# State sums of a selective scan: the D*u term written into PSUM by ScalarE instead of by diagonal matmuls, with all queue places set anew

## The chip, the cores and the metric

One core of a Trainium2 chip runs the whole program. The metric is device time in microseconds (us); the kernel before has a median of 370.45 us over 3 runs (370.4 to 373.81).

## What is computed

The input x has 4 batches of 256 tokens of width 256, the context 4 batches of 256 tokens of width 128. Two layers follow each other, and each adds two things to x: a selective scan over the context, gated by the normed x, and a feed-forward network on the normed x. All is f32. Cut to what matters (per batch, 256 channels, 16 states per channel):

```python
xc    = causal_conv4(in_proj(ctx)); u = silu(xc + conv_b)
dt, Bm, Cm = split(x_proj(u)); delta = softplus(dt_proj(dt) + dt_b)
state = state * exp(delta * A) + (delta * u) * Bm      # step by step over 256 tokens
y     = sum_over_16_states(state * Cm) + D * u
x     = x + y * silu(layernorm(x))
x     = x + ffn(layernorm(x))     # layer 0: gated, hidden 1024; layer 1: 8 experts of 176, top 2
```

## The kernel before, in words

The work is cut into nine passes, one for each layer and batch in the order of `ORDER` (line 34). Passes 2, 3, 6, 7 and 8 are layer 1 (experts, `moe`); the last batch of layer 1 is split into two half-length passes, 7 (`FIRST`, 128 tokens) and 8 (`SECOND`, the other 128, whose scan starts from carried states). A pass has eight blocks: 2 channel halves h by 4 groups g, 72 blocks in all. A block is a tile of 128 partitions (32 channels by 4 states) by 4 x 256 columns.

A block goes through four engines. ScalarE writes the decays exp(delta*A) from `spread` into one of two PSUM tiles `hp` (`decay`, L846, two halves of two instructions). GpSimd writes (delta*u)*B into one of eight `ring` buffers (`times_b`, L1172). VectorE scans (`scan`, L978) and multiplies by C into the ring (`times_c`, L985), or GpSimd does the C product for the blocks in `C_ON_POOL` (L1185). TensorE then sums over states for a channel half of four blocks (`sum_half`, L636): it first multiplies u by a diagonal matrix of D (L644, start of the accumulation; `ddiag` is made by VectorE in `constants`, L1118), then adds 16 small matmuls with a selection matrix (L649), all into `yps`, a tile of one PSUM bank that holds both halves. VectorE multiplies by the gate (`gate_y`, L1002). `y_gated` counts these, and `sum_half` waits for the one before. `times_b` of block k waits until the sum that read its ring buffer is done.

After both halves: transpose of y (`turn_y`, L659), `add_y`, statistics, the power on GpSimd (`power`, L1198 to L1206), `ffn_norm` (ScalarE, L868), `turn_x` (PE, L669), `keep_xt` (ScalarE, L878). Then groups of hidden columns: `gate` and `up` matmuls (L695 dense, L700 experts), `tanh` (L893), `silu` (L1042), `hidden` on VectorE or GpSimd (L1192; `keep_up`, L902/L908, copies for GpSimd), for experts `turn_h` and `keep_h`, and `down` (L720, L731) with `add_down`. In expert passes `route`, `top2`, `route_exp` and `route_w` make the weights.

Ahead of the scans, five units (`UNITS`, line 36: layer, first batch, batches) are prepared: `conv` (L612), `conv_silu` (L765, or L773 and L776 with `conv_u` on VectorE for units 2 to 4), `project_x` (L623), `keep_x` (L783), `project_dt` (L633), and the chain to delta and delta*u (`val_chain`: VectorE for unit 0, GpSimd for the others, L502 to L521). The SyncE queue stores B and C rows, loads them replicated (`load_rep`) and spreads `val` over partitions (`fill`, L562), pass by pass; `fill` of a pass waits on `decayed` and `weighted` of the blocks that used the buffer before.

The order on each engine is written out by hand in the table `SLOT`: every step has a number, and each engine runs its steps in the order of these numbers. Block k is scanned at slot 8k and multiplied by C at 8k + 4 on VectorE; ScalarE's two decay halves stand at 8k - 8 and 8k - 4. A number is only a place in the queue of its engine, not a time. Three general PSUM banks (seven before slot -52 and after the last scan) are handed out in the order of the slots too.

```python
            for slot in SLOTS:
                k, part = divmod(slot // TICK + 2, 2)
                if slot % TICK == 0 and 0 <= k < NBLK:
                    decay(k, part)
```

Of the kernel before, what the change touches and what calls it, by code (L numbers as in the profile page):

```python
# [120 lines left out]
def silu_on_act(p):  # L121
# [14 lines left out]
    "make_a": (-144,),  # L136
    "constants": (-13,),
# [4 lines left out]
    "keep_x": (-127, -5, 55, 193, 308),  # L142
    "project_dt": (-75, -15, 45, 201, 291),
    "dt_abs": (-90, 19, 66, 204, 317),
    "dt_exp": (-87, 23, 73, 206, 319),
    "dt_more": (31, 31, 76, 206, 319),
    "dt_ln": (-77, 34, 94, 214, 322),
    "lost": (-52, -18, 84, 185, 317),
    "log": (-32, -17, 95, 192, 325),
    "delta": (-26, -5, 95, 200, 331),  # L150
    "delta_u": (-18, 12, 101, 211, 345),
    "times_b": (-122, -122, -58, -52, -49, -43, -39, 16, 23, 40, 45, 54, 69, 80, 92, 114, 121, 126, 126, 126, 130,
# [3 lines left out]
    "c_pool": (-46, -45, -45, -45, -45, 16, 16, 24, 24, 24, 24, 24, 24, 24, 115, 115, 133, 133, 139, 139, 139, 172,  # L156
# [3 lines left out]
    "sum_half": (25, 47, 116, 143, 185, 196, 233, 260, 269, 309, 354, 382, 425, 455, 474, 520, 570, 627),  # L160
    "gate_y": (38, 71, 116, 133, 185, 195, 237, 271, 316, 325, 353, 387, 440, 454, 497, 512, 624, 645),
    "gate_stats": (-137, -2, 159, 216, 416, 477),
    "gate_aggr": (-68, -2, 163, 221, 425, 478),
    "gate_power": (-136, -126, 156, 196, 404, 487),
    "gate_silu": (-76, -32, 181, 231, 437, 485),
    "turn_y": (62, 143, 201, 262, 323, 392, 455, 530, 633),
    "add_y": (72, 136, 195, 274, 331, 400, 457, 518, 662),
    "ffn_stats": (73, 137, 200, 276, 333, 405, 463, 523, 670),
    "ffn_aggr": (78, 138, 200, 278, 335, 406, 463, 524, 670),
    "ffn_power": (74, 127, 181, 275, 335, 400, 467, 554, 749),  # L170
    "ffn_norm": (81, 152, 207, 285, 347, 411, 469, 538, 736),
    "turn_x": (62, 150, 220, 267, 340, 400, 461, 555, 640),
    "keep_xt": (90, 157, 213, 289, 353, 413, 479, 550, 738),
    "route": (222, 272, 464, 582, 687),
    "top2": (221, 291, 477, 554, 770),
    "route_exp": (222, 291, 484, 565, 738),
    "route_w": (223, 292, 487, 588, 770),
    "gate": (66, 98, 110, 118, 152, 158, 177, 188, 223, 227, 232, 232, 238, 244, 246, 249, 273, 277, 281, 289, 294,
             302, 313, 334, 361, 361, 376, 384, 404, 409, 441, 443, 467, 467, 475, 482, 490, 512, 514, 531, 595, 606,
             613, 625, 647, 710, 722, 749),  # L180
    "tanh": (95, 102, 117, 118, 161, 162, 173, 185, 215, 222, 229, 241, 243, 251, 258, 262, 290, 293, 301, 312, 319,
             321, 326, 347, 362, 362, 381, 398, 416, 426, 448, 449, 484, 484, 487, 487, 494, 506, 512, 530, 614, 617,
             631, 677, 766, 777, 793, 805),
    "silu": (100, 114, 122, 130, 162, 162, 176, 188, 221, 226, 229, 240, 240, 249, 258, 275, 292, 293, 308, 309, 322,
             324, 329, 354, 364, 365, 387, 395, 421, 434, 449, 449, 480, 482, 489, 490, 497, 509, 512, 531, 605, 617,
             627, 628, 628, 628, 628, 628),
# [6 lines left out]
    "hidden": (103, 119, 125, 126, 164, 164, 177, 193, 198, 218, 218, 223, 247, 249, 264, 284, 285, 297, 306, 311,
               324, 325, 341, 359, 368, 385, 389, 392, 430, 434, 440, 458, 490, 490, 490, 494, 499, 510, 515, 603,
               612, 625, 717, 743, 802, 805, 807, 807),
    "turn_h": (240, 248, 258, 259, 261, 273, 308, 319, 323, 343, 368, 368, 485, 499, 523, 524, 547, 554, 631, 633,
               633, 751, 758, 762),
    "keep_h": (252, 259, 260, 271, 274, 291, 321, 326, 329, 361, 365, 371, 491, 501, 516, 525, 546, 554, 712, 714,
               716, 806, 810, 810),
    "down": (147, 149, 202, 219, 263, 292, 324, 385, 396, 399, 457, 457, 533, 587, 639, 791),  # L200
    "add_down": (153, 211, 283, 320, 345, 408, 415, 476, 541, 712, 724, 808),
# [98 lines left out]
def build(nc, x, ctx_t, in_proj_t, conv_w, params, dt_proj_t, w_gate_t, w_up_t, w_down_t,  # L300
# [4 lines left out]
    with ctx:  # L305
# [3 lines left out]
        def sem(name):  # L309
            return ctx.enter_context(nc.semaphore(name))  # L310
# [21 lines left out]
        ddiag = sb("ddiag", [P, 2 * HV, P])  # L332
# [46 lines left out]
        zeroed, wconv_made, a_exp, a_made, diag_made = (sem(n) for n in (  # L379
            "zeroed", "wconv_made", "a_exp", "a_made", "diag_made"))  # L380
# [209 lines left out]
        def _(pe):  # L590
# [142 lines left out]

            for slot in SLOTS:
# [24 lines left out]
        def _(act):  # L759
# [166 lines left out]
            for slot in SLOTS:  # L926
# [3 lines left out]
                for kind, p, *at in AT.get(slot, []):  # L930
# [34 lines left out]
        def _(dve):  # L965
# [196 lines left out]
        def _(pool):  # L1162
# [45 lines left out]

            nc.gpsimd.memset(half[:], -0.5).then_inc(half_set, 1)
# [74 lines left out]
```

## Time and profile before

| | |
|---|---|
| median of 3 runs | 370.45 us (370.4 to 373.81) |
| the profiled execution | 371.93 us, its span 370.1 us |
| mean granted TensorE clock | 0.963 of full speed |
| PE busy | 321.7 us (87% of the span) |
| PEld (weight loads, beside PE) | 220.1 us (59%) |
| DVE (VectorE) | 285.1 us (77%) |
| ACT (ScalarE) | 254.1 us (69%) |
| POOL (GpSimd) | 276.0 us (75%) |

The span runs from the first to the last instruction of one profiled execution; the time of an execution has some 1.8 us around it. Lines such as L644 are lines of the kernel. "a <- b" after an operation is output from inputs by the names of the tiles. A bracket behind a row gives how long its engine sat idle before it, and what ended that.

### The profile page before, as it was taken

What the parts mean: (1) busy time and instruction counts of PE and PEld (TensorE: products, weight loads), DVE (VectorE), ACT (ScalarE), POOL (GpSimd) and SP (SyncE); (2) the same over time, 40 slices, a digit from 0 to 9 for tenths busy, and PEclk for the clock granted to TensorE, in tenths of its full rate; (3) what the DMA queues carried; (4) which work ended last, traced back from release to release, by engine and by line L of the source; (5) the groups of instructions that cost most, each with busy time, mean ns of one, the idle gap of its engine ahead of it and who ended that gap; (6) DMA issues with size and microseconds to landing.
All of it is one profiled execution on the core that took longest, in us unless ns stands there. A gap on an engine that the chain in (4) does not pass through costs nothing.

```text
span 370.1 us, 5591 instructions
## 1 busy us (share of the span) xinstructions
PE 321.7 (87%) x1732; PEld 220.1 (59%) x1732; DVE 285.1 (77%) x405; ACT 254.1 (69%) x541; POOL 276.0 (75%) x212
## 2 busy tenths in 40 slices
PE   1839699459879999788999999999999999999996
PEld 1524233237667657345664667778777766786765
DVE  1182969989998967999989859899897869994230
ACT  2398997987655996987747786675495687653341
POOL 0108999999999999599877999999999455440201
PEclk9988789959999999999999999999999999999999
DMA  7259746964873622018524430455130113000000
GB/s 240 100 150 229 307 115 150 311 262 105 193 141 78 149 66 57 0 26 199 109 66 108 105 83 0 115 121 107 29 73 15 29 30 86 30 15 3 28 2 14
DMA packets 33438, 37.44 MB, mean 101 GB/s; under 512 B 3288, under 2 KB 31896, under 8 KB 32640
## 3 DMA queue, kind: packets, MB, share of 16 engines
q1 hardware_dynamic: 33120, 36.81, 38.2%
q8 instruction: 14, 0.23, 0.3%
q10 hardware_dynamic: 288, 0.26, 0.2%
q14 instruction: 16, 0.13, 0.1%
HBM read 18.97 MB, written 1.31 MB: 55 GB/s over the span
## 4 chain that ended last, share of the span: by engine, by line
PE 60%; POOL 19%; issue 7%; DVE 6%; ACT 3%; DMA 3%; SPq 1%; POOLq 0%; ACTq 0%; DVEq 0%
PE gen L700 13%; PE gen L695 12%; POOL ring L1172 10%; PE gen L731 9%; PE gen L720 7%; PE yps L649 5%; PE hp L700 3%; POOL ring L1185 3%; PE gen L612 2%; PE gen L711 2%; DMA hid<-in_proj_t 2%; POOL val L513 2%; POOL val L517 2%; PE hp L731 1%; PE yps L644 1%
## 5 line engine op out<-in xcount | busy, mean ns | idle before, releaser
L1172 POOL TENSOR_TENSOR ring<-spread,bcrep 128x1024 f32<-128x1024 f32 (+2 forms) x72 | 151.4, 2119 | 5.1 <-DMA spread<-val 5.1
L846 ACT ACTIVATE hp<-spread,par 128x256 f32<-128x256 f32 (+2 forms) x288 | 115.3, 442 | 21.2 <-DVE ring L985 15.5
L978 DVE TENSOR_TENSOR_SCAN hp<-hp,ring 128x1024 f32<-128x1024 f32 (+2 forms) x52 | 101.9, 1960 | 2.0 <-ACT hp L846 1.2
L700 PE MATMUL gen<-w,xnt 128*128 128x352 f32 x216 | 71.6, 470 | 5.5 <-DVE th L1042 2.4
L700 PEld LDWEIGHTS gen<-w,xnt 128*128 128x128 f32 x216 | 38.4, 190 | 30.8 <-DVE th L1042 6.3
L1192 POOL TENSOR_TENSOR hid<-th,upc 128x352 f32<-128x352 f32 (+1 forms) x25 | 26.2, 1054 | 39.0 <-ACT th L891 13.8
L985 DVE TENSOR_TENSOR ring<-hp,bcrep 128x1024 f32<-128x1024 f32 (+1 forms) x52 | 54.7, 1051 | 0.7
L978 DVE TENSOR_TENSOR_SCAN ring<-hp,ring 128x1024 f32<-128x1024 f32 x20 | 45.7, 2283 | 8.9 <-ACT hp L846 8.5
L1185 POOL TENSOR_TENSOR ring<-ring,bcrep 128x1024 f32<-128x1024 f32 x20 | 47.0, 2357 | 1.0 <-DVE ring L978 1.0
L612 PE MATMUL gen<-ctxt,hid 128*128 128x512 f32 (+1 forms) x72 | 33.8, 631 | 11.8 <-DVE hid L1108 8.2
L893 ACT ACTIVATE th<-gen 128x352 f32<-128x352 f32 (+1 forms) x42 | 21.4, 509 | 22.8 <-PE gen L700 13.2
L731 PE MATMUL gen<-w,hid 128*128 128x256 f32 x154 | 34.6, 381 | 0.1
L695 PE MATMUL gen<-xnt,wg 128*128 128x256 f32 x128 | 31.4, 397 | 3.1 <-ACT xnt L878 2.4
L720 PE MATMUL gen<-wd,hid 128*128 128x256 f32 x128 | 30.3, 396 | 3.2 <-POOL hid L1192 2.4
L612 PEld LDWEIGHTS gen<-ctxt,hid 128*128 128x128 f32 x72 | 16.8, 240 | 27.2 <-issue 25.8
L731 PEld LDWEIGHTS gen<-w,hid 128*128 128x128 f32 x154 | 28.9, 190 | 5.2 <-DVE hid L1057 0.8
L649 PE MATMUL yps<-ring,par 128*32 128x256 f32 (+1 forms) x576 | 31.4, 358 | 0.0
L695 PE MATMUL gen<-xnt,wu 128*128 128x256 f32 x128 | 30.3, 383 | 0.6 <-DVE th L1042 0.6
L1042 DVE SCALAR_TENSOR_TENSOR th<-th,gen 128x352 f32<-128x352 f32 (+1 forms) x42 | 24.1, 575 | 8.0 <-ACT th L893 7.9
L695 PEld LDWEIGHTS gen<-xnt,wg 128*128 128x128 f32 x128 | 24.8, 198 | 8.7 <-ACT xnt L878 3.3
L1198 POOL TENSOR_TENSOR ve<-mv,eps 128x2 f32<-128x2 f32 (+2 forms) x15 | 3.0, 198 | 35.8 <-DVE mv L1012 35.7
L720 PEld LDWEIGHTS gen<-wd,hid 128*128 128x128 f32 x128 | 25.1, 199 | 7.3 <-POOL hid L1192 2.8
(120 smaller groups left out, 419.9 us busy)
## 6 DMA issues: line engine op xcount, KB each, us to landing
spread<-val SPq DMA_DIRECT2D x112, 128.0 KB, 2.4
bcrep<-bc_rows SPq DMA_DIRECT2D x32, 256.0 KB, 6.6
w<-w_t SPq DMA_DIRECT2D x3, 1408.0 KB, 8.9
spread<-val SPq DMA_DIRECT2D x32, 64.0 KB, 2.0
xs<-x SPq DMA_DIRECT2D x2, 512.0 KB, 7.4
wg<-w_gate_t SPq DMA_DIRECT2D x1, 1024.0 KB, 5.3
wu<-w_up_t SPq DMA_DIRECT2D x1, 1024.0 KB, 7.2
wd<-w_down_t SPq DMA_DIRECT2D x1, 1024.0 KB, 9.4
```

The lines of the kernel that those rows point to most:

```text
L612: last = nc.tensor.matmul(ps[:, 0:L * nb], wconv[:, lay * HV + h, k, :], ctxt[:, b0:b0 + nb, k:k + L], start=(k == 0), stop=(k == DC - 1))
L649: last = nc.tensor.matmul(yps[GC * g:GC * (g + 1), h, 0:k], sely, states(ring[:, (NG * n + g) % NR], p, k)[:, m, :], start=False, stop=(m ...
L695: last = nc.tensor.matmul(ps[:, a * L:(a + 1) * L], w[:, k, (2 * j + a) * P:(2 * j + a + 1) * P], tokens(p)[:, k, :], start=(k == 0), stop ...
L700: last = nc.tensor.matmul(ps[:, 0:EC], tokens(p)[:, k, i * P:(i + 1) * P], w[:, k, EC * c:EC * (c + 1)], start=(k == 0), stop=(k == KX - 1))
L720: last = nc.tensor.matmul(ps[:, t * DX:(t + 1) * DX], hid[:, p % 2, k, t * P:(t + 1) * P], wd[:, k, :], start=(k == 0), stop=(k == HID // ...
L731: last = nc.tensor.matmul(ps[:, 0:DX], hidt[t][:, k, :], w2[:, k, :], start=(k == 0), stop=(k == NK - 1))
L846: ins = nc.scalar.activation(states(hp[k % 2][:], p, n)[:, m, :], spread[:, g, 0, h, 0:n], ACT.Exp, scale=aneg[:, a:a + 1])
L978: nc.vector.tensor_tensor_scan(by_b if c_on_pool(k) else tile, tile, by_b, 0.0, ALU.mult, ALU.add)\
L985: nc.vector.tensor_tensor(states(ring[:, k % NR], p, step_of(p)), states(hp[k % 2][:], p, n)[:, :, n - step_of(p):n], rows_bc(p, 1), ALU.m ...
L1172: ins = nc.gpsimd.tensor_tensor(to, spread[:, g, 1, h, 0:n].unsqueeze(1).to_broadcast([P, NM, n]), rows_bc(p, 0), ALU.mult)
L1185: nc.gpsimd.tensor_tensor(tile, tile, rows_bc(p, 1), ALU.mult)\
L1192: nc.gpsimd.tensor_tensor(hidden_cols(p, j), buffer(th, first_group(p) + j, p), buffer(upc, pool_groups(p, j) - 1, p), ALU.mult).then_inc( ...
```

## The change

ScalarE gets a step `seed_y(p)`: before the sums of a pass it writes D*u for both halves into `yps`, and the selection matmuls add to it. Two matmuls with zeros open the bank once at the start. The diagonal matmuls and `ddiag` go. `sum_half` waits for the seeds (`y_seeded`). The C product of block 50 (pass 6, its third) moves from GpSimd to VectorE. Every row of `SLOT` has new numbers; of these the lines are shown that are spoken of below (the two lines ahead of `ddiag` are the second lines of the row of `up`; pass 5 has its four numbers from 411 on before and from 410 on after).

```diff
-             (1, 0, 1, 0, 1, 1, 1, 0),
+             (1, 0, 0, 0, 1, 1, 1, 0),
...
-    "conv": (-151, -126, -73, -45, -33, -16, -7, 30, 39, 40),
-    "conv_silu": (-139, -127, -68, -61, 1, 15, 41, 52, 56, 64),
-    "conv_u": (7, 19, 45, 56, 58, 64),
-    "project_x": (-122, -37, 15, 194, 289),
...
+    "conv": (-135, -120, -114, -110, -69, -2, 32, 48, 59, 67),
+    "conv_silu": (-137, -125, -65, -46, -22, -13, 39, 50, 54, 62),
+    "conv_u": (-22, 9, 45, 52, 64, 68),
+    "project_x": (-116, -29, 68, 184, 288),
...
-    "times_b": (-122, -122, -58, -52, -49, -43, -39, 16, 23, 40, 45, 54, 69, 80, 92, 114, 121, 126, 126, 126, 130,
...
+    "times_b": (-87, -79, -74, -64, -62, -54, -52, -11, -7, 4, 34, 74, 74, 84, 88, 92, 124, 128, 131, 139, 150, 151,
...
-    "c_pool": (-46, -45, -45, -45, -45, 16, 16, 24, 24, 24, 24, 24, 24, 24, 115, 115, 133, 133, 139, 139, 139, 172,
...
+    "c_pool": (-53, -43, -43, -43, -43, -8, -8, 25, 25, 25, 25, 25, 25, 25, 117, 117, 144, 144, 155, 155, 155, 168,
...
+    "seed_y": (-59, 102, 154, 222, 278, 342, 420, 459, 551),
-    "sum_half": (25, 47, 116, 143, 185, 196, 233, 260, 269, 309, 354, 382, 425, 455, 474, 520, 570, 627),
-    "gate_y": (38, 71, 116, 133, 185, 195, 237, 271, 316, 325, 353, 387, 440, 454, 497, 512, 624, 645),
+    "sum_half": (51, 72, 86, 129, 174, 210, 235, 266, 281, 306, 337, 380, 412, 435, 487, 504, 592, 638),
+    "gate_y": (51, 75, 124, 128, 185, 197, 230, 265, 317, 332, 366, 381, 443, 451, 498, 518, 591, 699),
...
-    "hidden": (103, 119, 125, 126, 164, 164, 177, 193, 198, 218, 218, 223, 247, 249, 264, 284, 285, 297, 306, 311,
...
+    "hidden": (101, 118, 129, 132, 166, 175, 181, 190, 212, 225, 226, 228, 242, 252, 264, 292, 292, 296, 303, 311,
...
-           311, 320, 324, 356, 375, 375, 380, 411, 411, 435, 448, 469, 480, 483, 489, 503, 504, 523, 532, 617, 624,
...
+           311, 325, 359, 364, 370, 380, 410, 423, 427, 451, 484, 484, 490, 490, 499, 500, 515, 520, 605, 620, 620,
...
-        ddiag = sb("ddiag", [P, 2 * HV, P])
+        zeros = sb("zeros", [P, L])
...
             def sum_half(p, h):
-                lay, b = ORDER[p]
-                n = 2 * p + h
-                if n == 0:
-                    pe.wait_ge(diag_made, 1)
-                if n >= 1:
+                n, k = HV * p + h, step_of(p)
+                pe.wait_ge(y_seeded, HV * (p + 1))
+                if h:
                     pe.wait_ge(y_gated, n)
-                at, k = L * b + begin(p), step_of(p)
-                nc.tensor.matmul(yps[:, h, 0:k], ddiag[:, lay * HV + h, :], u[:, lay, h, at:at + k],
-                                 start=True, stop=False, skip_group_check=True)
                 wait_c(pe, NG * (n + 1) - 1)
...
+            pe.wait_ge(zeros_set, 1)
+            for h in range(HV):
+                last = nc.tensor.matmul(yps[:, h, :], zeros[:, 0:P], zeros[:], start=(h == 0), stop=(h == HV - 1),
+                                        skip_group_check=True)
+            last.then_inc(y_opened, 1)
...
+            def seed_y(p):
+                lay, b = ORDER[p]
+                at, k = L * b + begin(p), step_of(p)
+                act.wait_ge(y_opened, 1)
+                act.wait_ge(in_par, 16)
+                if p:
+                    act.wait_ge(y_gated, HV * p)
+                for h in range(HV):
+                    wait_read(act, ("conv", unit_of(p), h))
+                    nc.scalar.activation(yps[:, h, 0:k], u[:, lay, h, at:at + k], ACT.Copy, scale=chan[:, lay, h, 2:3])\
+                        .then_inc(y_seeded, 1)
...
             def constants():
-                for a in range(2 * HV):
-                    ins = nc.vector.tensor_scalar(ddiag[:, a, :], idn, chan[:, a // HV, a % HV, 2:3], None, ALU.mult)
-                ins.then_inc(diag_made, 1)
                 scale_taps(1)
...
+            nc.gpsimd.memset(zeros[:], 0.0).then_inc(zeros_set, 1)
```

## Rows read from the trace of the kernel before

**Rows 1.** The page: busy time by engine (part 1), and the chain's shares (part 4).
```profile
PE 321.7 (87%) x1732; PEld 220.1 (59%) x1732; DVE 285.1 (77%) x405; ACT 254.1 (69%) x541; POOL 276.0 (75%) x212
...
PE 60%; POOL 19%; issue 7%; DVE 6%; ACT 3%; DMA 3%; SPq 1%; POOLq 0%; ACTq 0%; DVEq 0%
```
**Rows 2.** Windows: start:end, length, busy us (instructions) per engine, clock, DMA share, GB/s.
```profile
30.00:107.00 77.00, 60.66 (x285) 33.60 (x284) 66.86 (x57) 62.09 (x125) 76.03 (x41) 0.88 0.72 203
107.00:180.00 73.00, 65.19 (x356) 43.54 (x357) 64.67 (x79) 58.69 (x119) 68.50 (x50) 0.98 0.36 84
180.00:341.00 161.00, 156.71 (x908) 114.56 (x909) 136.12 (x211) 106.60 (x256) 123.09 (x100) 1.00 0.28 63
```
**Rows 3.** The chain that ended last, in order of time: start us, us, what.
```profile
107.22 4.58 PE gen L720 x20
...
123.56 0.43 PE yps L644 x2
...
157.01 2.36 POOL val L513
...
325.39 0.22 PE yps L644 x2
```
**Rows 4.** Timeline, DVE and PE at the last scans: start us, us, instruction.
```profile
332.24 0.69 DVE L985 TENSOR_TENSOR ring<-hp,bcrep 128x512 f32<-128x512 f32 x1
...
341.32 0.38 PE L644 MATMUL yps<-u,ddiag 128*128 128x128 f32 x2
```
**Rows 5.** Timeline of ACT (decays) and of PE (first groups of pass 0).
```profile
84.64 1.66 ACT L846 ACTIVATE hp<-spread,par 128x256 f32<-128x256 f32 x4
...
304.89 0.66 ACT L846 ACTIVATE hp<-spread,par 128x128 f32<-128x128 f32 x2
...
79.75 3.40 PE L695 MATMUL gen<-xnt,wg 128*128 128x256 f32 x8 [0.96 <-ACT xnt L878]
82.98 1.89 PE L695 MATMUL gen<-xnt,wu 128*128 128x256 f32 x8
```
**Rows 6.** Timeline of ACT and DVE around the gate of pass 6.
```profile
283.73 0.65 ACT L846 ACTIVATE hp<-spread,par 128x128 f32<-128x128 f32 x2
...
284.54 0.42 DVE L1002 TENSOR_TENSOR sz<-yps,sz 128x256 f32<-128x256 f32 x1 [2.13 <-PE yps L649]
```
**Rows 7.** Timeline of POOL, PE, DVE and ACT in the first 42 us.
```profile
10.88 0.20 POOL L1198 TENSOR_TENSOR ve<-mv,eps 128x4 f32<-128x4 f32 x1 [9.98 <-DVE mv L1012]
...
30.23 11.59 POOL L1172 TENSOR_TENSOR ring<-spread,bcrep 128x1024 f32<-128x1024 f32 x5 [1.12 <-DMA spread<-val]
41.79 4.67 POOL L1185 TENSOR_TENSOR ring<-ring,bcrep 128x1024 f32<-128x1024 f32 x2
...
8.18 6.74 PE L612 MATMUL gen<-ctxt,hid 128*128 128x256 f32 x16 [8.18 <-DVE hid L1108]
...
28.34 1.90 PE L623 MATMUL gen<-u,par 128*40 128x256 f32 x4 [6.39 <-ACT u L765]
30.17 7.74 PE L612 MATMUL gen<-ctxt,hid 128*128 128x512 f32 x16
...
34.51 2.29 DVE L978 TENSOR_TENSOR_SCAN ring<-hp,ring 128x1024 f32<-128x1024 f32 x1 [7.21 <-ACT hp L846]
...
27.78 0.47 ACT L765 ACTIVATE u<-gen,par 128x256 f32<-128x256 f32 x1
...
35.21 0.67 ACT L773 ACTIVATE th<-gen,chanh 128x512 f32<-128x512 f32 x1
```
**Rows 8.** Timeline around `down(0)`, and groups by line: count | busy us, mean ns.
```profile
105.90 1.27 POOL L1192 TENSOR_TENSOR hid<-th,upc 128x512 f32<-128x512 f32 x1
...
112.28 0.60 ACT L878 ACTIVATE xnt<-gen 128x512 f32<-128x512 f32 x1 [0.95 <-PE gen L669]
...
L1172 POOL TENSOR_TENSOR ring<-spread,bcrep 128x1024 f32<-128x1024 f32 x56 | 131.0, 2358 | 1.1 <-DMA spread<-val 1.1
L985 DVE TENSOR_TENSOR ring<-hp,bcrep 128x1024 f32<-128x1024 f32 x36 | 43.7, 1214 | 0.4
```

More of the change, by code:

```diff
@@ L162 @@
[L162 to L186, printed above, removed]
@@ L193 @@
-    "hidden": (103, 119, 125, 126, 164, 164, 177, 193, 198, 218, 218, 223, 247, 249, 264, 284, 285, 297, 306, 311,
[L194 to L199, printed above, removed]
@@ L200 @@
-    "down": (147, 149, 202, 219, 263, 292, 324, 385, 396, 399, 457, 457, 533, 587, 639, 791),
-    "add_down": (153, 211, 283, 320, 345, 408, 415, 476, 541, 712, 724, 808),
+    "make_a": (-134,),
+    "constants": (-49,),
+    "conv": (-135, -120, -114, -110, -69, -2, 32, 48, 59, 67),
+    "conv_silu": (-137, -125, -65, -46, -22, -13, 39, 50, 54, 62),
+    "conv_u": (-22, 9, 45, 52, 64, 68),
+    "project_x": (-116, -29, 68, 184, 288),
+    "keep_x": (-116, -7, 63, 185, 308),
+    "project_dt": (-115, 20, 68, 210, 297),
@@ new lines @@
+    "dt_abs": (-116, -4, 69, 188, 313),
+    "dt_exp": (-116, 8, 73, 193, 313),
+    "dt_more": (19, 19, 77, 204, 314),
+    "dt_ln": (-111, 30, 92, 216, 335),
+    "lost": (-108, -49, 88, 206, 327),
+    "log": (-96, -22, 90, 212, 338),
+    "delta": (-89, -16, 91, 222, 352),
+    "delta_u": (-88, -14, 91, 224, 357),
+    "times_b": (-87, -79, -74, -64, -62, -54, -52, -11, -7, 4, 34, 74, 74, 84, 88, 92, 124, 128, 131, 139, 150, 151,
[3 rows of a table added]
+    "c_pool": (-53, -43, -43, -43, -43, -8, -8, 25, 25, 25, 25, 25, 25, 25, 117, 117, 144, 144, 155, 155, 155, 168,
[3 rows of a table added]
@@ new lines @@
+    "seed_y": (-59, 102, 154, 222, 278, 342, 420, 459, 551),
+    "sum_half": (51, 72, 86, 129, 174, 210, 235, 266, 281, 306, 337, 380, 412, 435, 487, 504, 592, 638),
+    "gate_y": (51, 75, 124, 128, 185, 197, 230, 265, 317, 332, 366, 381, 443, 451, 498, 518, 591, 699),
+    "gate_stats": (-112, -28, 157, 217, 420, 478),
+    "gate_aggr": (-111, -28, 170, 217, 425, 479),
+    "gate_power": (-120, -95, 163, 210, 444, 483),
+    "gate_silu": (-97, -45, 183, 228, 438, 486),
+    "turn_y": (72, 131, 212, 268, 315, 385, 453, 553, 662),
@@ new lines @@
+    "add_y": (78, 131, 198, 271, 334, 385, 459, 531, 717),
+    "ffn_stats": (78, 131, 198, 277, 340, 387, 462, 539, 749),
+    "ffn_aggr": (79, 132, 202, 279, 340, 394, 463, 555, 750),
+    "ffn_power": (82, 136, 191, 273, 346, 405, 473, 658, 781),
+    "ffn_norm": (80, 150, 210, 281, 350, 398, 469, 575, 685),
+    "turn_x": (79, 142, 213, 276, 340, 394, 475, 589, 676),
+    "keep_xt": (90, 152, 213, 285, 358, 415, 478, 590, 704),
+    "route": (227, 278, 476, 613, 712),
+    "top2": (218, 288, 478, 590, 750),
@@ new lines @@
+    "route_exp": (217, 293, 484, 610, 723),
+    "route_w": (220, 291, 483, 609, 750),
+    "gate": (82, 105, 114, 123, 154, 156, 169, 180, 213, 228, 230, 230, 241, 245, 249, 269, 278, 278, 287, 293, 299,
+             299, 311, 325, 346, 350, 372, 385, 407, 410, 433, 433, 480, 480, 487, 488, 498, 500, 500, 554, 607, 616,
+             618, 634, 723, 726, 737, 746),
+    "tanh": (93, 115, 125, 135, 167, 167, 173, 185, 216, 223, 229, 242, 243, 250, 254, 274, 291, 292, 300, 309, 320,
+             322, 334, 338, 364, 369, 383, 394, 417, 422, 449, 449, 484, 484, 488, 493, 501, 507, 512, 537, 590, 620,
+             654, 661, 714, 723, 729, 737),
@@ new lines @@
+    "silu": (101, 116, 124, 128, 163, 172, 177, 189, 218, 228, 235, 241, 241, 249, 259, 281, 288, 289, 300, 310, 326,
+             327, 332, 351, 366, 370, 381, 388, 423, 430, 450, 451, 479, 479, 490, 492, 507, 510, 521, 537, 627, 635,
+             674, 678, 678, 678, 678, 678),
+    "up": (83, 83, 107, 126, 158, 158, 169, 196, 224, 240, 240, 240, 243, 245, 252, 252, 283, 283, 286, 296, 310, 311,
+           311, 325, 359, 364, 370, 380, 410, 423, 427, 451, 484, 484, 490, 490, 499, 500, 515, 520, 605, 620, 620,
+           631, 739, 747, 748, 752),
@@ L202 @@
+    "turn_h": (243, 247, 249, 264, 270, 284, 305, 308, 316, 340, 344, 378, 492, 492, 523, 536, 557, 577, 639, 649,
+               656, 768, 768, 768),
+    "keep_h": (250, 252, 262, 271, 279, 294, 326, 331, 338, 361, 365, 381, 498, 503, 525, 527, 543, 550, 661, 661,
+               700, 748, 760, 800),
+    "down": (133, 134, 212, 212, 274, 297, 326, 385, 385, 404, 471, 472, 574, 577, 672, 773),
+    "add_down": (145, 215, 285, 317, 354, 403, 416, 476, 559, 660, 766, 814),
 }
@@ L378, in build @@
         half_made, sigm_step = sem("half_made"), sem("sigm_step")
-        zeroed, wconv_made, a_exp, a_made, diag_made = (sem(n) for n in (
-            "zeroed", "wconv_made", "a_exp", "a_made", "diag_made"))
+        zeroed, wconv_made, a_exp, a_made = (sem(n) for n in ("zeroed", "wconv_made", "a_exp", "a_made"))
+        zeros_set, y_opened, y_seeded = sem("zeros_set"), sem("y_opened"), sem("y_seeded")
         bank_full = [sem(f"bank_full{i}") for i in range(7)]
@@ L944, in _ @@
                         dt_more(p)
+                    elif kind == "seed_y":
+                        seed_y(p)
                     elif kind == "gate_silu":
```

22 lines of the change are left out of this document (5 added, 17 removed), and 12 rows, old and new, of the table SLOT.

## The prediction

> **What bounds the kernel now.** I read the chain of work that ended last first: PE has 60% of it, POOL 19% [rows 1]. Then one table of windows, cut where the chain changes hands [rows 2]. From 30 to 107 us the chain runs down POOL, which is busy 76.03 of 77 us. At 107.22 it passes to PE [rows 3]. From 107 to 180 us nothing is full (PE 65.19 of 73, DVE 64.67, POOL 68.50) and the chain still steps through POOL's `val` work. From 180 to 341 us PE is busy 156.71 of 161 us: only 4.3 us are empty, against 24.9 on DVE and 37.9 on POOL. Last I read where the scans end: the last C product of DVE ends at 332.93 us (332.24 + 0.69), yet PE reaches its last state sum only at 341.32 [rows 4]. So PE is 8.4 us behind the scans, and it alone sets the end.
>
> **The diagonal matmuls go.** Each state sum begins with a pair of L644. On the chain a full pair is worth 0.43 us, a half-length one 0.22 [rows 3]. All eighteen are 14 x 0.43 + 4 x 0.22 = 6.9 us of PE. What counts is what lies on the chain: nine full pairs (the first at 123.56) and then three short ones (the last at 325.39), 9 x 0.43 + 3 x 0.22 = 4.5 us. The others lie in stretches where PE waits for somebody. I take -4.5 (ends 0 and -6.9). The lag of 8.4 us is the cover for this: until PE has gained that much, the scans are not what is late next.
>
> **ScalarE's seeds come.** Two activations of 128x256 per pass for passes 0 to 6, of 128x128 for 7 and 8. The nearest rows are decays, which also go from SBUF to PSUM with a per-partition scale: four take 1.66 us, so a pair 0.83, and a half-length pair 0.66 [rows 5]. That is 7 x 0.83 + 2 x 0.66 = 7.1 us more on ACT, which is busy 106.6 of 161 us in the PE stretch [rows 2] and has 3% of the chain, 11 us, of its 254.1 busy [rows 1]. At that share, 7.1 x 11/254 gives +0.3, which I take (ends 0 and +7.1).
>
> The seed also waits. `seed_y(p)` needs the gate of the pass before (`gate_y(p-1, 1)`, on DVE), since both halves share one bank. Behind it in ACT's queue stand the decays, for which DVE's scans wait. And `sum_half(p, 0)` now waits for the seed. Against the old times the seeds of passes 2 to 6 and 8 come microseconds after their gate. Two places are tight. For p=1 the seed stands behind the decays of block 13, which ended at 84.64 + 1.66 = 86.3, so it ends near 87.2; PE, with three groups now ahead of it (79.75 + 3.2 + 2 x 1.9), is there near 86.7 and idles 0.5 us [rows 5]. That is hidden: PE waits for POOL's last hidden product of pass 0 anyway (below). For p=7 the seed stands between the two decay halves of block 58, and the gate it needs ended at 284.96, 1.2 us after the second half had begun (283.73) [rows 6]. But `sum_half(6, 1)` now goes ahead of `up(5, 3)`, some 1.9 us earlier, so I cost this at nothing; with that cover gone it is 1.2 us.
>
> **The start.** Gone are DVE's four `ddiag` products near 23.6 us; new are a memset of 128x256 on POOL and two opening matmuls on PE. POOL idles 9.98 us before its first work and PE 8.18 us [rows 7]; two pairs at 0.43 are 0.9 us, and the memset lies between a 128x4 operation (0.20) and a 128x1024 one (2.36) [rows 7, 8]. Both fit, cost 0. DVE's saving is hidden too, because POOL's first product waits for the DMA of `spread` (the 1.12 us before 30.23) [rows 7].
>
> ACT now does both halves of `conv_silu(2)` before the first decay. Along the queues: the last `conv_silu` of unit 1 (27.78) ends with the seed ahead of it near 29.1, `project_x(1)` takes 1.9, `conv(2, 1)` half of 7.74, which makes 34.9; a tanh of 0.67 and a copy as long, a `keep_x` and the decays of block 0 (0.83 each half) follow, so the first scan starts near 38.2 in place of 34.51 [rows 7, 5]. Later by 3.7 us, but POOL does not read a scan until its first C product, which stood at 41.79 and now has six B products (2.3 each) ahead of it instead of five, near 44.1. Cost 0, as POOL is the chain here; 3.7 with that cover gone.
>
> **The moves.** (a) `hidden(0, 3)` passes `times_b(19)` on POOL and comes one B product, 2.36 us [rows 8], earlier. The move at 107.22 to PE hangs on it [rows 3, 8]. But the next step for PE is `keep_xt(1)` on ACT (112.28), behind a decay, so about half gets through, 1.2 us, and the mixed stretch to 180 us may swallow it: I take -0.6 (ends 0 and -2.4). The fills that SP issues on `weighted` start with block 20, so block 19 being later holds no DMA. (b) The C product of block 50 goes from POOL (2.36) to DVE (1.21) [rows 8], near 258 us, where PE is the chain: 0 (ends -2.4 and +1.2). (c) All other moves reorder queues whose work is the same. What they can win after 180 us is PE's 4.3 empty microseconds; what they can lose is not bounded by a row, and the nearest is the 1.2 to 3.7 us of one stall above. I take 0. SP's own list is unchanged; its transfers move only with what they wait for.
>
> **Sum.** The profiled execution took 371.93 us (span 370.1, 1.8 around it): 371.93 - 4.5 + 0.3 - 0.6 = 367.1. It lay 1.5 us above the median of the runs, 370.45, so against that 365.6 us, a gain of 1.3%.
>
> **A rule that speaks against it.** The PE windows above say that PE is full [rows 2]. The Trainium skill, page Perfetto Trace Analysis, section Identifying the Most-Contended Engine, says in my words that busy time of matmuls is no measure of how near TensorE is to its limit, that the time of its weight loads is a better one, and that the engine with the highest occupancy should be improved first. By it, weight loads at 59% of the span (PEld [rows 1]) put PE behind DVE at 77%, and the change would take work from the wrong engine. This case's rows bear it out only before 180 us; whether it holds after that, the run decides. It is the first rival.
>
> **Rivals.** *One: PE's time is given back.* The scan ring (ACT, DVE, POOL) paces the kernel and PE only fills up behind it: a sum that starts 0.43 earlier then waits for its C products. For it: the chain is off PE between 146 and 166 us (157.01 is POOL's [rows 3]). Against it: PE's 4.3 empty us of 161, and the 8.4 us lag. Time: 370.45 + 0.3 = 370.8.
>
> *Two: the new places also empty PE's waits.* For it: several old waits come from order alone, and DVE and POOL have idle time after 180 us. All 4.3 us gone: 365.6 - 4.3 = 361.3.
>
> *Three, slower: ACT's queue stalls at the seeds.* PE runs behind the scans, so gates come late, and a seed that waits for a gate holds all decays behind it; DVE then lacks its next block, and PE's sums come later still. Price: the seeds' whole 7.1 us plus the 1.2 us of the one overlap seen, in each of passes 5 to 8, 4.8: 11.9. Time: 370.45 - 5.1 + 11.9 = 377.3. It decides the sign once seeds cost the scans more than 5.1 us. Against it: seven of the eight waits have microseconds to spare.
>
> **How the numbers follow.** A measurement of this kernel tells about 1% from no change, so faster means under 366.75 and slower over 374.15. The forecast has 0.50, with a range of its own of 363 to 368.4; rival one 0.20, two 0.19, three 0.11. Faster: 0.43 of the forecast's 0.50, all of rival two and 0.02 of one, 0.64. Slower: rival three, 0.11. The same: 0.25. The range runs from 358.9 (rival two with the diagonal pairs off the chain, another 2.4 us, counted as well) to 372.0 (rival one, with the p=7 stall of 1.2 us); what it leaves out is rival three and the far edge of two.
>
> **What would show it.** Right: PE's busy time near 315 us; ACT's near 261; the last C product still near 333 us and the last state sum 3 to 5 us earlier than 341.3; no ACT wait on DVE's `sz` of more than a microsecond; the first scan near 38 us with POOL still unbroken from 30 us. Wrong: a last C product as late as the end is early, ACT idle before `yps` rows, PE waiting for `yps` from ACT after 107 us, or new gaps on PE after 180 us that add up to 4 us or more.

## The result, and the profile after

The kernel after takes 368.86 us (median of 20 runs, 365.96 to 371.45), the kernel before 372.0 us (20 runs beside them): ratio 0.9916, 95% interval 0.9894 to 0.9938. That is 3.1 us (2.3 to 3.9). The working had summed 4.8 us, from 371.93 to 367.1, and had then taken off another 1.5 us because the first three runs of before lay low. The profiled execution of the kernel after took 371.45 us, the longest of the twenty; 2.85 us of it lie outside its span of 368.6.

The page of the kernel after, parts 1 and 4:

```profile
PE 322.0 (87%) x1700; PEld 217.1 (59%) x1700; DVE 287.1 (78%) x402; ACT 262.2 (71%) x561; POOL 273.8 (74%) x212
...
PE 23%; POOL 19%; issue 8%; DVE 4%; ACT 4%; POOLq 0%; ACTq 0%; DVEq 0%
```

The shares of the chain add up to 58% here and to 99% before [rows 1], so they are not compared. ScalarE grew by 8.1 us, where 7.1 were worked out. TensorE lost 32 matmuls and no busy time: 322.0 us where 315 was forecast [rows 1]. The same windows as before, and two cut finer (columns as in [rows 2]):

```profile
30.00:107.00 77.00, 58.85 (x278) 33.49 (x277) 66.92 (x57) 62.03 (x125) 75.56 (x45) 0.84 0.72 203
107.00:180.00 73.00, 62.88 (x341) 40.48 (x339) 65.33 (x79) 59.81 (x124) 68.36 (x46) 0.95 0.35 83
180.00:341.00 161.00, 157.14 (x928) 113.85 (x929) 139.73 (x217) 111.12 (x269) 122.35 (x101) 0.99 0.28 64
152.00:154.00 2.00, 0.00 (x0) 0.00 (x0) 1.86 (x8) 0.80 (x3) 0.60 (x1) 0.84 0.00 0
154.00:160.00 6.00, 5.00 (x28) 2.37 (x32) 3.99 (x4) 5.13 (x8) 4.88 (x3) 0.50 0.01 3
```

The column to read is the granted clock, the third from the end: 0.88, 0.98 and 1.00 before [rows 2], 0.84, 0.95 and 0.99 now. From 152 to 154 us TensorE does nothing, and from 154 to 160 us it has half its clock, the lower of its two levels (1.2 of 2.4 GHz). TensorE in that stretch (start, us, what, idle before):

```profile
147.36 0.95 PE L675 MATMUL gen<-par,xnt 128*128 128x8 f32 x8
...
150.34 1.45 PE L696 MATMUL gen<-w,xnt 128*128 128x352 f32 x4 [0.31 <-DVE th L1057]
155.00 2.72 PE L696 MATMUL gen<-w,xnt 128*128 128x352 f32 x4 [3.21 <-ACT upc L921]
157.65 3.15 PE L645 MATMUL yps<-ring,par 128*32 128x256 f32 x32
```

This is the start of pass 2, the first with experts. The first expert groups now stand ahead of the routing (147.36), so the routing's weights come late: `keep_up(2, 0)` on ScalarE needs them before it can empty a PSUM bank, and TensorE waits 3.21 us for that bank. Then four matmuls take 2.72 us instead of 1.45, and a state sum 3.15 instead of 1.93. The chain of ScalarE behind that wait:

```profile
154.25 0.71 ACT L921 ACTIVATE upc<-gen,wtok 128x176 f32<-128x176 f32 x2 [1.45 <-DVE wtok L1116]
```

There is a second such stretch at 191 to 194 us (not in the second profile of this kernel, "after again" below), and the sum at 68.01 us took 3.60. Where the saved busy time went can be estimated from these rows: 1.3 + 1.2 us at 155, 1.6 us at 190 (eight matmuls in 4.17 us, 2.61 at full clock), 1.7 us at 68, and 2.1 us for the opening matmuls. Without these 7.9 us TensorE would stand at 314; the kernel before has, from 107 us on, one such stretch in its 321.7, of 1.7 us at 137 us.

At the end of the scans (DVE, then PE):

```profile
328.63 0.69 DVE L1000 TENSOR_TENSOR ring<-hp,bcrep 128x512 f32<-128x512 f32 x1
...
339.22 1.08 PE L645 MATMUL yps<-ring,par 128*32 128x128 f32 x32
```

The scans end 3.6 us earlier and the last state sum begins 2.1 us earlier than before [rows 4]. TensorE's lag grew from 8.4 to 9.9 us. The forecast's signs were a last C product still near 333 us, which did not come, and a last state sum 3 to 5 us earlier. In a second profile of the same kernel (after again, mean clock 0.953 instead of 0.949) the scans end at 327.13 us and the last state sum begins at 337.04, 4.3 us earlier than before, with the same lag.

The 20 executions split by their mean clock: 14 at 0.949 to 0.954 with a median of 369.2 us, 6 at 0.962 or 0.963 with 366.8 us.

### The profile page after: what moved, and what is told of

It is laid out like the page before. It is cut to its first block, busy times and chain, and to the rows that moved or that the text cites. A ratio compares the mean times of both kernels' runs of the same rounds, so it can differ in the third digit from the quotient of the medians.

```text
span 368.6 us, 5571 instructions
## 1 busy us (share of the span) xinstructions
PE 322.0 (87%) x1700; PEld 217.1 (59%) x1700; DVE 287.1 (78%) x402; ACT 262.2 (71%) x561; POOL 273.8 (74%) x212
## 4 chain that ended last, share of the span: by engine, by line
PE 23%; POOL 19%; issue 8%; DVE 4%; ACT 4%; POOLq 0%; ACTq 0%; DVEq 0%
POOL ring L1184 9%; PE gen L696 8%; PE gen L727 4%; POOL ring L1197 4%; PE hp L696 3%; POOL hid L1204 3%; PE yps L645 2%; PE gen L716 2%; DVE ring L993 1%; ACT upc L921 1%; ACT hp L847 1%; POOL rstd L1213 1%; POOL val L508 1%; POOL val L503 1%; POOL val L518 1%
## 5 line engine op out<-in xcount | busy, mean ns | idle before, releaser
L993 DVE TENSOR_TENSOR_SCAN hp<-hp,ring 128x1024 f32<-128x1024 f32 (+2 forms) x53 | 104.3, 1968 | 3.5 <-POOL ring L1184 2.0
L696 PE MATMUL gen<-w,xnt 128*128 128x352 f32 x216 | 74.1, 484 | 6.5 <-ACT upc L921 4.1
L993 DVE TENSOR_TENSOR_SCAN ring<-hp,ring 128x1024 f32<-128x1024 f32 x19 | 43.3, 2282 | 3.9 <-ACT hp L847 3.9
L1197 POOL TENSOR_TENSOR ring<-ring,bcrep 128x1024 f32<-128x1024 f32 x19 | 44.7, 2356 | 0.0
L613 PE MATMUL gen<-ctxt,hid 128*128 128x512 f32 (+1 forms) x64 | 31.7, 658 | 12.9 <-DVE hid L1123 7.7
L727 PE MATMUL gen<-w,hid 128*128 128x256 f32 x176 | 39.9, 381 | 0.1
L645 PE MATMUL yps<-ring,par 128*32 128x256 f32 (+1 forms) x576 | 34.4, 382 | 2.4 <-POOL ring L1197 1.7
L727 PEld LDWEIGHTS gen<-w,hid 128*128 128x128 f32 x176 | 32.7, 190 | 6.3 <-ACT hid L931 1.0
L645 PEld LDWEIGHTS yps<-ring,par 128*32 128x32 f32 x576 | 18.5, 116 | 18.8 <-issue 13.5
L691 PEld LDWEIGHTS gen<-xnt,wu 128*128 128x128 f32 x128 | 24.6, 196 | 7.3 <-issue 2.4
```

The source lines that it names most:

```text
L613: last = nc.tensor.matmul(ps[:, 0:L * nb], wconv[:, lay * HV + h, k, :], ctxt[:, b0:b0 + nb, k:k + L], start=(k == 0), stop=(k == DC - 1))
L691: last = nc.tensor.matmul(ps[:, a * L:(a + 1) * L], w[:, k, (2 * j + a) * P:(2 * j + a + 1) * P], tokens(p)[:, k, :], start=(k == 0), stop ...
L696: last = nc.tensor.matmul(ps[:, 0:EC], tokens(p)[:, k, i * P:(i + 1) * P], w[:, k, EC * c:EC * (c + 1)], start=(k == 0), stop=(k == KX - 1))
L727: last = nc.tensor.matmul(ps[:, 0:DX], hidt[t][:, k, :], w2[:, k, :], start=(k == 0), stop=(k == NK - 1))
L993: nc.vector.tensor_tensor_scan(by_b if c_on_pool(k) else tile, tile, by_b, 0.0, ALU.mult, ALU.add)\
L1197: nc.gpsimd.tensor_tensor(tile, tile, rows_bc(p, 1), ALU.mult)\
```

## The experiments

Sixteen runs, each timed in five rounds beside the kernel before. The three theories of the expectations are told in the first of them. Where microseconds are given for a ratio, they are its distance from 1 times 372.

| kernel | median us (runs) | ratio to before, 95% |
|---|---|---|
| after (first set) | 368.86 (20) | 0.9916 (0.9894 to 0.9938) |
| after again | 369.21 (12) | 0.9940 (0.9910 to 0.9969) |
| seeds only, old places | 369.77 (12) | 0.9951 (0.9921 to 0.9981) |
| seeds only, gap filled | 369.29 (12) | 0.9941 (0.9917 to 0.9965) |
| places only, diagonal matmuls kept | 370.41 (12) | 0.9956 (0.9916 to 0.9995) |
| places only, stall filled | 368.63 (12) | 0.9938 (0.9909 to 0.9967) |
| no D*u, old places | 367.79 (8) | 0.9902 (0.9868 to 0.9936) |
| no D*u, new places | 368.3 (6) | 0.9899 (0.9855 to 0.9942) |
| diagonal matmuls twice | 375.68 (6) | 1.0119 (1.0078 to 1.0160) |
| hidden product ahead, alone | 371.39 (12) | 0.9995 (0.9969 to 1.0022) |
| after, stall filled | 366.22 (6) | 0.9852 (0.9815 to 0.9889) |
| after, stall filled, again | 366.65 (6) | 0.9885 (0.9853 to 0.9917) |
| after, stall filled, tail changed | 366.92 (11) | 0.9892 (0.9859 to 0.9926) |
| after, stall filled, seeds twice | 367.2 (6) | 0.9895 (0.9852 to 0.9938) |
| after, tail changed | 367.74 (10) | 0.9891 (0.9860 to 0.9922) |
| after, routing first | 367.35 (8) | 0.9912 (0.9878 to 0.9946) |
| after, routing first, gate silu later | 375.25 (11) | 1.0083 (1.0056 to 1.0109) |

**The parts alone.** The seeds at the old places: the kernel after with the `SLOT` and `C_ON_POOL` of before, and one row more.

```diff
+    "seed_y": (-30, 100, 156, 218, 276, 340, 408, 462, 530),
```

> The seeds in place of the diagonal matmuls, with every other step at the places of the kernel before (and the C product of block 50 on GpSimd). The whole change gained 3.1 us of 372.0. Theory one (the prices were right, the new places gave part of it back): this gains the 4.2 us that the sum gave to the diagonal matmuls and the seeds, ratio near 0.989. Theory two (the scans or GpSimd pace the kernel and TensorE's time is worth little): 0 to 1 us, ratio 0.997 to 1.000. Theory three (the seeds hold ScalarE's decays up): slower than before, ratio over 1.00, with ScalarE idle before its seeds or DVE idle before scans.

Measured: 1.8 us less (0.7 to 2.9), between the theories. The new places alone are the kernel before with the `SLOT` of after (without `seed_y`) and its `C_ON_POOL`.

> The places of the kernel after (and the C product of block 50 on VectorE), with the diagonal matmuls as before and no seeds. Theory one: slower than before by 1 us or about the same, ratio 1.000 to 1.004, with the TensorE stall near 155 us and the two table loads near 350 us as in the kernel after. Theory two: the gain of the change is that of its places, so this gains 2 to 3 us, ratio 0.992 to 0.995. Theory three: the places gain more than 3 us by themselves, ratio under 0.992, and the seeds take some of it away.

Measured: 1.6 us less (0.2 to 3.1), where the forecast gave the moves 0.6. So theory one's "no gain from the places" falls, if narrowly, and by these two medians each half of the change has about half of the gain. Next, TensorE's time by itself, once taken away and once doubled:

```diff
-                nc.tensor.matmul(yps[:, h, 0:k], ddiag[:, lay * HV + h, :], u[:, lay, h, at:at + k],
-                                 start=True, stop=False, skip_group_check=True)
...
-                                                start=False, stop=(m == NM - 1), skip_group_check=True)
+                                                start=(m == 0), stop=(m == NM - 1), skip_group_check=True)
```

> The kernel before without its diagonal matmuls and without anything in their place: D*u is left out of the sums. It prices TensorE's 6.9 us alone, with no work added to ScalarE. Theory one: a gain of 4.5 us, ratio near 0.988, and TensorE's busy time near 315 us. Theory two: a gain of 0 to 1 us, and idle TensorE time grows by what its busy time loses. Theory three: 4.5 us or more here, and the difference to the seeds at the same places is what they cost ScalarE, over 2 us.

```diff
+                for _ in range(2):
+                    nc.tensor.matmul(yps[:, h, 0:k], ddiag[:, lay * HV + h, :], u[:, lay, h, at:at + k],
+                                     start=True, stop=False, skip_group_check=True)
```

> The kernel before with every pair of diagonal matmuls done twice (the second overwrites the first, the result is the same): 6.9 us more on TensorE. Theory one: the price per pair holds in this direction too, 4.5 us or a little more slower, ratio 1.012 to 1.018. Theory two: under 1.5 us, ratio under 1.004. Theory three says nothing of it.

Measured: 3.6 us less (2.4 to 4.9) and 4.4 us more (2.9 to 6.0). Both intervals hold the 4.5 of the working; theory two falls. The end of the scans in the kernel without D*u (DVE, then PE):

```profile
328.28 0.69 DVE L983 TENSOR_TENSOR ring<-hp,bcrep 128x512 f32<-128x512 f32 x1
337.24 1.08 PE L647 MATMUL yps<-ring,par 128*32 128x128 f32 x32
```

The last state sum begins 4.1 us ahead of the kernel before [rows 4], and the scans end 4.0 us ahead of it, though only TensorE's work was changed. The same two places in other profiles (us; a sum with diagonal matmuls begins with them):

| kernel | last C product ends | last state sum begins | lag | from there to the end of the span |
|---|---|---|---|---|
| before | 332.93 | 341.32 | 8.4 | 28.8 |
| no D*u, old places | 328.97 | 337.24 | 8.3 | 28.8 |
| diagonal matmuls twice | 337.78 | 346.39 | 8.6 | 28.8 |
| seeds only, old places | 330.38 | 338.51 | 8.1 | 28.7 |
| places only | 329.08 | 339.70 | 10.6 | 29.5 |
| after | 329.32 | 339.22 | 9.9 | 29.4 |
| after again | 327.13 | 337.04 | 9.9 | 29.4 |
| after, stall filled (below) | 326.12 | 336.02 | 9.9 | 29.4 |

The lag goes with the order of the queue and hardly with the amount of TensorE's work: the scans come earlier or later together with the sums. So the scans follow TensorE, and the 8.4 us are no reserve that a faster TensorE would use up. The stretch behind the last state sum is 0.6 us longer at the new places.

**The stall of pass 2.** Two attempts by order. The first moved two places:

```diff
-    "gate_silu": (-97, -45, 183, 228, 438, 486),
+    "gate_silu": (-97, -45, 183, 231, 438, 486),
...
-    "route": (227, 278, 476, 613, 712),
+    "route": (213, 278, 476, 613, 712),
```

> The kernel after, with two places undone: the routing of pass 2 ahead of the first expert group on TensorE again, and the gate's silu for pass 3 behind the second copy of pass 2 on ScalarE. In the kernel after TensorE sat idle from 151.8 to 155.0 us there, the granted clock stood at 0.50 from 154 to 160 us, and by the executions' mean clocks this happened in 14 of 20 (mean clock 0.949 to 0.954, median 369.0 us) and not in 6 (0.962 or 0.963, median 366.8 us). Theory one, sharpened (TensorE's prices were right, and gaps that let its clock fall gave a part of the gain back): the stall shrinks under 2 us, most executions have a mean clock of 0.96 or more, and the median comes to 366.5 to 367.5 us, 1.5 to 2.5 us under the kernel after. Theory two (the scans pace): no change, 368.9 us, though the clock rises. Theory three (ScalarE's seeds): no change.

Measured: 6 us slower than after. VectorE, at the gate of pass 3:

```profile
163.48 0.42 DVE L1017 TENSOR_TENSOR sz<-yps,sz 128x256 f32<-128x256 f32 x1 [6.96 <-ACT sz L872]
```

The sum was there; the silu that I had moved was not, and all scans queue behind VectorE's wait. With the line of `route` alone:

> The kernel after with one place undone: the routing of pass 2 ahead of the first expert group on TensorE. With the gate's silu moved as well the time went to 375.3 us, because VectorE then waited 7.0 us for that silu at the gate of pass 3. If that wait was all of the loss and the earlier routing shortens TensorE's stall (3.2 to 2.0 us in that run): a mean clock of 0.958 or more in most executions and 366.5 to 368 us, ratio 0.985 to 0.990. If the earlier routing itself costs (the second expert group comes later, the stall only moves): 369 us or more, ratio 0.992 or over.

Measured: 3.3 us under before, no different from after. In its profile TensorE waits 1.93 and then 2.04 us instead of 3.21 at once, the sum still takes 3.26 us, and by the mean clocks the fall came in fewer executions (3 of 8 at 0.953 to 0.958). This order shortened the stall and did not remove it. So work of no use was put into it instead:

```diff
-                    for k in range(KX):
+                    for k in list(range(KX)) * (3 if (which, p, j) == ("gate", 2, 2) else 1):
```

> The kernel after, with the third gate group of pass 2 on TensorE computed three times over, into the same bank (the last time counts), so that 2.5 us of the idle 3.2 us at 151.8 us are filled with work of no use. If the clock's fall is what costs there, more work makes the kernel faster: granted clock 1.00 from 152 to 160 us, most executions at a mean clock of 0.96 and the median 1.0 to 2.0 us under the kernel after, 367 to 368 us. If the wait itself is what costs, the time stays at 368.9 us or grows by a microsecond.

Measured: 366.22 us, and 366.65 us on another chip ("again"):

> The kernel after with the filler in the stall of pass 2, once more: it took 366.2 us, 0.9852 of the kernel before, in 6 executions. If that holds: 366 to 367 us, ratio 0.984 to 0.989, all of it under the 0.9916 of the kernel after.

All twelve executions have a mean clock of 0.962 to 0.967, and none took over 367.82 us. TensorE with the filler, and its windows:

```profile
150.31 3.82 PE L696 MATMUL gen<-w,xnt 128*128 128x352 f32 x12 [0.31 <-DVE th L1057]
154.99 1.45 PE L696 MATMUL gen<-w,xnt 128*128 128x352 f32 x4 [0.87 <-ACT upc L921]
156.37 1.93 PE L645 MATMUL yps<-ring,par 128*32 128x256 f32 x32
```

```profile
152.00:154.00 2.00, 2.00 (x8) 1.03 (x6) 1.86 (x8) 0.77 (x3) 0.58 (x1) 1.00 0.00 0
154.00:160.00 6.00, 4.82 (x41) 2.29 (x40) 5.60 (x6) 5.35 (x9) 4.89 (x3) 1.00 0.01 3
```

The bank comes free at the same time, 154.99 for 155.00; the wait is the same. What differs is the clock, 1.00 for 0.50, and the sum ends 2.5 us earlier. So in these two profiles the fall of the clock costs there, and not the wait. The same filler with the diagonal matmuls kept:

> The new places with the diagonal matmuls as before and no seeds (that alone took 0.9956 of the time before), and the filler in the stall of pass 2. It prices the new places without the fall of the clock. If the clock's fall is a price of the places and not of the seeds: a gain like that of the filler in the kernel after, about 1.5 to 2.4 us, so 368 to 369 us, ratio 0.989 to 0.992. If it needs the shorter sums (the diagonal matmuls keep TensorE busier): no gain, 370.4 us, ratio 0.9956.

Measured: 2.3 us under before, against 1.6 without it; the intervals overlap, so a gain is likely and not shown. With the diagonal matmuls TensorE's wait there was shorter: 2.31 us in the profile of the places alone, 3.21 after and 3.22 with neither seeds nor diagonal matmuls at the new places. So part of what the change saves on TensorE goes into this wait.

The kernel before has falls of its own, which the filler's ratios count as gain. Of its 98 executions beside these runs, 17 have a mean clock of 0.967, with a median of 369.6 us; the seven executions with the filler at 0.966 or 0.967 have 366.1. Compared like with like, the change is worth 3.5 us.

**The seeds' price.** Without seeds at the new places (D*u left out), and twice with the filler (each seed also written to an unused SBUF tile):

> The kernel after without its seeds (and without diagonal matmuls): D*u is left out of the sums. It prices the seeds' 7.1 us of ScalarE at the new places. Theory one: 0.3 us or nothing under the kernel after, 368.5 to 368.9 us, at the same mean clocks. Theory two: nothing. Theory three: 2 us or more under it, 367 us or less, with ScalarE's decays earlier from pass 2 on.

```diff
+                    nc.scalar.activation(spare[:, h, 0:k], u[:, lay, h, at:at + k], ACT.Copy, scale=chan[:, lay, h, 2:3])
```

> The kernel after with the filler, and every seed done twice: a copy of the same size from the same input into an unused SBUF tile ahead of each write into PSUM, 7 us more on ScalarE. The forecast's price (ScalarE's share of the chain): 0.3 us more than with the filler alone, 366.5 us. By the runs without seeds (0.6 us at the new places, 1.8 us at the old ones): 0.6 to 1.8 us more, 366.8 to 368.0 us. Theory three (seeds hold the decays up): 3 us or more, 369 us or over.

Measured: 0.6 us less without them, and 0.6 to 1.0 us more (by the medians) with them doubled, both within the scatter. The 2 and 3 us of theory three did not come. At the old places the seeds take 1.8 us more than "no D*u". The profile there had a fall of the clock in the first down projection, so that gap was filled (the idle matmuls share a bank with the sums of that projection and change them):

```diff
+                        if p == 0 and t == 0 and k == 6:
+                            for _ in range(5):
+                                nc.tensor.matmul(ps[:, DX:2 * DX], hid[:, 0, 0, 0:P], wd[:, 0, :], start=True, stop=True,
+                                                 skip_group_check=True)
```

> The seeds at the places of the kernel before, and five idle matmuls into the unused half of the bank while TensorE waits for GpSimd in the first down projection. In the profile of the seeds alone at these places TensorE sat idle 2.55 us there, its clock then stood at 0.50 from 108 to 111 us and 20 matmuls took 6.27 us instead of 4.58. If that fall of the clock, and not ScalarE's time, is what separates the seeds from the kernel without D*u at the same places (369.8 and 367.8 us): 368.2 us or less, ratio 0.989 to 0.991. If it is ScalarE's time: 369.8 us, ratio 0.995.

Measured: no gain, and the profile says why. The 20 matmuls took 4.58 us again, pass 2's first gate came 1.7 us earlier, and then the clock fell at 136 us instead (0.67 from 136 to 141 us). By the first gate of pass 3 the two kernels are level, at 161.95 and 162.01 us. So my reading of that fall was wrong. The kernel without D*u has the same fall (0.68 from 136 to 141 us). What does separate the seeds from "no D*u" stands on ScalarE. With seeds, gap filled:

```profile
150.62 0.86 ACT L865 ACTIVATE yps<-u,par 128x256 f32<-128x256 f32 x2
...
152.21 0.47 ACT L979 ACTIVATE e<-top 128x1 f32<-128x1 f32 x2
...
154.51 1.30 ACT L925 ACTIVATE upc<-gen,wtok 128x176 f32<-128x176 f32 x4 [0.72 <-DVE wtok L1120]
```

and without D*u:

```profile
151.52 0.48 ACT L958 ACTIVATE e<-top 128x1 f32<-128x1 f32 x2
...
153.83 1.30 ACT L906 ACTIVATE upc<-gen,wtok 128x176 f32<-128x176 f32 x4 [0.46 <-DVE wtok L1099]
```

The seed of pass 3 stands ahead of the exponential of the routing, on which the weights, the copy and TensorE's bank hang: 0.69 us later there, 0.67 us at the next gate (161.95 for 161.28), and 1.14 us by the last gate, so in these two profiles more than half of it is there behind this one seed. At the new places that exponential goes ahead of the seed.

**Two smaller terms.** The tail: in the kernel after, the routing's exponential of pass 8 stands behind the first activation of that pass, which takes two more table loads.

```diff
-    "route_exp": (217, 293, 484, 610, 723),
+    "route_exp": (217, 293, 484, 610, 713),
```

> The kernel after, with the exponential of the routing of pass 8 ahead of the first activation of that pass on ScalarE again, which takes two of the three table loads at the tail (350 to 355 us) away. Theory one: the tail is the chain, so two loads of 1.28 us less and DVE's wait of 3.9 us shorter; the TensorE groups behind them waited only 0.8 us in all, so 0.5 to 1.0 us under the kernel after, 368.0 us. Theories two and three: the same, they say nothing of the tail.

> The kernel after with both edits that gained something by themselves: the third gate group of pass 2 computed three times over in TensorE's idle time, and the routing's exponential of pass 8 ahead of the first activation of that pass. The filler alone gave 366.2 us, the tail alone 0.9 us under the kernel after. If the two are independent (one keeps the clock up at 152 us, one saves table loads at the tail): 365.0 to 365.6 us, ratio 0.981 to 0.984, faster than both kernels. If the gain of the tail run was its better mean clock alone (0.963 in 7 of 10): 366.2 us.

Measured: 367.74 us alone, but 7 of its 10 executions happen to have a mean clock of 0.963, and those took 367.6 us where six of the kernel after at that clock took 366.8. With the filler it added nothing (366.92), and from the last state sum to the end of the span it takes 29.4 us, as without the edit. No gain from the loads shows. And the move that was priced by itself, `hidden(0, 3)` one B product earlier in the kernel before:

```diff
-    "times_b": (-122, -122, -58, -52, -49, -43, -39, 16, 23, 40, 45, 54, 69, 80, 92, 114, 121, 126, 126, 126, 130,
+    "times_b": (-122, -122, -58, -52, -49, -43, -39, 16, 23, 40, 45, 54, 69, 80, 92, 114, 121, 126, 126, 127, 130,
```

> The kernel before with one move: the last hidden product of pass 0 one B product earlier on GpSimd. The forecast gave it 0.6 us (ends 0 and 2.4). By the forecast: ratio 0.997 to 1.000, the first down projection resuming near 105 us instead of 107.2 and some of that still there at the end. If the places as a whole are worth the 1.6 us that they took by themselves, and this is the largest of them: 1 to 2 us, ratio 0.995 to 0.997. If the mixed stretch swallows it: no change.

Measured: 0.2 us less, from 1.2 less to 0.8 more: no change that shows. The down projection did run through without its wait, ending at 109.7 instead of 111.8 us, and TensorE then idled 1.45 us for the next step, with the clock at 0.57 from 112 to 116 us. The mark for the third set of runs, the kernel after itself, came out at the upper end of what was expected, 0.9940:

> The kernel after itself, unchanged, as the mark for the other runs of this call. All theories: 368.9 us, ratio 0.990 to 0.994, with most executions at a mean clock near 0.953.

## Why the prediction was wrong, and what of it held

*All other moves, 0.* This is the step that failed: "All other moves reorder queues whose work is the same. ... I take 0". These moves put the routing of pass 2 behind two expert groups. I had named the size of one such stall, 1.2 to 3.7 us, as the nearest row for what they could lose, and counted none. It came, 3.21 us, and what it cost was the clock behind it: with the bank coming free at the same time and the clock kept up, time came back. By the ratios, filling it gave back 2.4 us in one set and 1.2 in another; the second interval overlaps that of the kernel after, but all twelve executions are at or under 367.82 us. The moves also made the stretch behind the last state sum 0.6 us longer. By themselves they still won 1.6 us, those of `hidden(0, 3)` and block 50 among them. I checked what each moved step waits for, and not how long TensorE then stands idle between two groups, nor what its clock does behind that.

*Diagonal matmuls, -4.5.* The size held: 3.6 us by leaving them out, 4.4 us by doubling them. The reason held in part. That TensorE sets the end fits both runs, but "until PE has gained that much, the scans are not what is late next" does not: the scans ended 4.0 us earlier without the diagonal matmuls and 4.9 later with twice as many, and the lag stayed at 8.3 and 8.6 us. That also speaks against rival one, in which the scans set the pace. The rule of the Trainium skill (Perfetto Trace Analysis, Identifying the Most-Contended Engine) that I had weighed pointed away from TensorE, with weight loads at 59%. The runs that changed TensorE's time alone moved the kernel by four fifths to all of the forecast, so here work taken from TensorE paid; what work taken from VectorE would have gained, no run tested. Of rival one, the time given back at one place is what happened. Rival two did not come: TensorE's empty time from 180 to 341 us went from 4.3 to 3.9 us.

*Seeds, +0.3.* Too low by the medians: 0.6 to 1.0 us at the new places, 1.8 at the old. The share of the chain was a mean, and a pair of seeds cost 0.69 us, most of its 0.86, where it stood ahead of an instruction on which TensorE's next bank hung. Rival three's mechanism did not show: in the profile of the kernel after ScalarE never waited at a seed, pass 7's included.

*hidden(0, 3), -0.6.* 0.2 us, which does not exclude 0.6. The profile shows the 2.1 us that the down projection gained lost again by 116 us, as "the mixed stretch to 180 us may swallow it" had said. The C product of block 50, 0, was not tested by itself.

*Start, 0.* Held: first scan at 37.12 us (38.2 forecast), and GpSimd busy 75.56 of 77 us from 30 us on.

*From the profiled execution to the median, -1.5.* Wrong too: three runs gave 370.45 us, twenty 372.0, so the profiled execution lay at the median and 367.1 should have stood.

With the stall filled the change gains 4.3 to 5.5 us, and the sum said 4.8. That is in part luck: the errors of the seeds, of `hidden(0, 3)` and of the moves go both ways, and the kernel before pays for falls of its clock that the filled one does not have. Like with like it is 3.5 us.

What stays open: the parts do not add up exactly. 3.6 less for TensorE, 0.6 more for the seeds and 1.6 less for the places make 4.6, and 3.1 were measured. The longer wait of pass 2 (2.31 to 3.21 us) is one place where they meet, but the intervals are wide enough that scatter is part of it.

## What to carry to other kernels

When TensorE gets work taken away in a kernel that depends on others, look at where it will arrive early and wait: its clock can fall in or behind a wait that looked harmless, and the matmuls behind it then pay. For a change of order, list the new gaps on TensorE, and read the granted clock behind each of them beside the busy time; the sum of busy times does not show it. A lag between two engines is a reserve only if the earlier one does not wait for the later one: take work away from the later one and see whether both move. Useless matmuls in such a gap are a test that separates the wait from the clock, and here they also gave the fastest kernel of the study (366.2 and 366.7 us).

## What the runs showed of the hardware

The clock did not follow the length of a gap. It fell to 0.50 in or behind idle times of 3.21 us (after, 155 us) and 2.55 us (seeds at the old places, 107 us), and stayed at 1.00 behind 2.37 us in the kernel before at 107 us. But it also fell to 0.57 behind 1.45 us (hidden product ahead, 112 us), and in the kernel before at 137 us, to 0.66, right behind an idle time of 0.78 us, and with the same idle time of 0.78 us it stayed at 1.00 in the seeds-only run. The two profiles at that place, before and then seeds only (windows, columns as above):

```profile
136.00:141.00 5.00, 4.22 (x14) 3.23 (x12) 4.62 (x7) 4.80 (x6) 4.92 (x4) 0.66 0.63 170
```

```profile
136.00:141.00 5.00, 4.22 (x21) 3.52 (x21) 4.24 (x7) 4.91 (x7) 4.06 (x4) 1.00 0.62 139
```

TensorE shows the same busy time, 4.22 us of 5, in both, and 14 matmuls in one where the other does 21. Busy time counts a slow matmul as more work, so it hides such a fall, and only the clock column shows it. The same kernel takes the one path or the other from execution to execution: the 28 executions of the kernel before in the third set took 369.6 us (median) at a mean clock of 0.967, 370.4 at 0.963 and 372.7 at 0.958.
